# Row scan: transposes in two row tiles of 64 rows

### What does this kernel compute?

```python
# layer 0: group norm, then the 32 x 32 lowest Fourier modes mixed by W, inverse transform, residual
x = x + irfft2(pad(einsum('bxyc,xycd->bxyd', rfft2(gn(x))[:, :32, :32], W)))

# layer 1: group norm, then a scan over the 512 rows, residual
rows = transpose(gn(x), (1, 0, 2, 3))
def step(carry, row):                # carry: (8, 512, 32)
    r = relu(conv_row(row + carry) + b)   # 5 taps along the row, 32 -> 32 channels
    return r, r
x = x + transpose(scan(step, 0, rows), (1, 0, 2, 3))
```

### What was edited?

Each transpose of a 128 x 128 block becomes two, of 64 rows by 128 columns each, on the two row halves of TensorE, and each half writes its own bank. In the transposes of relu the second group uses the halves the other way round for the banks, and waits on a semaphore (rt_first) that the first group's last transpose raises; the banks ps6 and ps7 are freed together, as are ps2 and ps3 of x1's transposes. The normalise instructions go by bank, and for pairs 2 and 3 they are split in two halves. The layout of x1 and the places of images in the output rows follow; the stores of images 4 to 7 go out as two DMAs of two rows each in place of one of four.

```diff
--- before.py
+++ after.py
@@ -169,7 +169,7 @@
         x_in = [region(64 + 16 * s, 16).rearrange("p (b h n) -> p b h n", b=B, h=CH) for s in range(2)]
 
 
-        x1 = [region(16 * s, 16).rearrange("p (g h q b n) -> p g h q b n", g=G, h=CH, q=2, b=BG) for s in range(4)]
+        x1 = [region(16 * s, 16).rearrange("p (h q g b n) -> p h q g b n", h=CH, q=2, g=G, b=BG) for s in range(4)]
         out_rows_sb = [region(149 + 16 * s, 16).rearrange("p (b h n) -> p b h n", b=B, h=CH) for s in range(2)]
 
 
@@ -211,6 +211,7 @@
         xin_in = [sem(f"xin_in{s}") for s in range(2)]
         vc_in = [sem(f"vc_in{s}") for s in range(4)]
         idft_begun, conv_begun = sem("idft_begun"), sem("conv_begun")
+        t_begun, rt_begun, rt_first = sem("t_begun"), sem("rt_begun"), sem("rt_first")
         y_done, x1_done, t_done, gx_done = sem("y_done"), sem("x1_done"), sem("t_done"), sem("gx_done")
         u_done, conv_done, r_done, rt_done = sem("u_done"), sem("conv_done"), sem("r_done"), sem("rt_done")
         out_done = sem("out_done")
@@ -222,6 +223,7 @@
                 eng.wait_ge(s, value)
 
         XT_USE = 16 * HH
+        STORED = 16 * (BG + 2 * BG)
 
         def turn_modes(eng, b, written, count, read):
 
@@ -326,9 +328,14 @@
             def store_chunk(c, c_slot):
                 sp.wait_ge(out_done, 8 * c + 8)
                 sp.wait_ge(norm1_ready, 1)
-                for b in range(B):
+                for b in range(BG):
                     sp.dma_start(out_rows[b, :, bass.ds(CH * c, CH), :], out_rows_sb[c_slot][:, b]
                                  ).then_inc(stored[c_slot], 16)
+                for b in range(BG, B):
+                    for odd in range(2):
+                        held = 3 * BG - 1 - b if odd else b
+                        sp.dma_start(out_rows[b, :, bass.ds(CH * c + odd, CH // 2, 2), :],
+                                     out_rows_sb[c_slot][:, held, odd::2]).then_inc(stored[c_slot], 16)
 
 
 
@@ -359,7 +366,7 @@
             for s in range(4):
                 store_chunk(CHUNKS - 4 + s, s % 2)
             for s in range(2):
-                sp.wait_ge(stored[s], 128 * (CHUNKS // 2))
+                sp.wait_ge(stored[s], STORED * (CHUNKS // 2))
 
 
         @block.gpsimd
@@ -529,17 +536,19 @@
                         if half == 1:
                             ins.then_inc(y_done, 1)
 
-            def transpose_x1(n, slot, pair, k):
-                wait(pe, gx_done, 2 * (n - 1) + k + 1)
+
+            def transpose_x1(n, slot, pair):
+                wait(pe, gx_done, 2 * n)
+                pe.sem_inc(t_begun, 1)
                 g, a = divmod(pair, 2)
-                if k == 1 and g == 1:
-                    a = 1 - a
-                for h in range(k, CH, 2):
+                for h in range(CH):
+                    held = 1 - a if g == 1 and h % 2 == 1 else a
                     for qh in range(2):
-                        at = P * (2 * (h // 2) + qh)
-                        last = nc.tensor.transpose(ps[2 + k][:, at:at + P],
-                                                   x1[slot][:, g, h, qh, 2 * a:2 * a + 2, :].rearrange("p b n -> p (b n)"),
-                                                   ident)
+                        at = 64 * (2 * h + qh)
+                        for jh in range(2):
+                            rows = slice(64 * jh, 64 * jh + 64)
+                            v = x1[slot][rows, h, qh, g, 2 * held:2 * held + 2, :].rearrange("p b n -> p (b n)")
+                            last = nc.tensor.transpose(ps[2 + jh][:, at:at + 64], v, ident[rows, rows])
                 last.then_inc(t_done, 1)
 
             def moving(g, m):
@@ -566,23 +575,31 @@
                         if m == 2:
                             last.then_inc(conv_done, 1)
 
+
             def transpose_r(t, t_slot, g):
                 pe.wait_ge(r_done, 2 * t + g + 1)
-                wait(pe, out_done, 2 * (t - 1) + g + 1)
-                order = -1 if g == 1 and t_slot % 2 == 0 else 1
-                bank = ps[6 + g][:, :].rearrange("p (a b q n) -> p a b q n", a=2, b=2, q=2)
+                if g == 0:
+                    wait(pe, out_done, 2 * t)
+                else:
+                    pe.wait_ge(rt_first, t + 1)
+                pe.sem_inc(rt_begun, 1)
                 for a in range(2):
+                    held = 1 - a if g == 1 and t_slot % 2 == 1 else a
                     for qh in range(2):
                         at = P * (2 * a + qh)
-                        last = nc.tensor.transpose(bank[:, a, ::order, qh, :], r[g][t_slot % 2][:, at:at + P], ident)
-                last.then_inc(rt_done, 1)
+                        to = 64 * (2 * (2 * g + held) + qh)
+                        for bank in range(2):
+                            half = bank ^ g
+                            rows = slice(64 * half, 64 * half + 64)
+                            last = nc.tensor.transpose(ps[6 + bank][:, to:to + 64], r[g][t_slot % 2][rows, at:at + P],
+                                                       ident[rows, rows])
+                last.then_inc(rt_first if g == 0 else rt_done, 1)
 
             def prep_t(n, s):
                 slot, pair = s // 4, s % 4
                 if pair == 0:
                     pe.wait_ge(x1_done, 2 * n + 8)
-                for k in range(2):
-                    transpose_x1(n, slot % 4, pair, k)
+                transpose_x1(n, slot % 4, pair)
 
             pe.wait_ge(v_copied_act, V_ACT * 8)
             pe.wait_ge(v_copied_dve, V_DVE * 8)
@@ -674,19 +691,26 @@
                 else:
 
                     act.wait_ge(u_done, 2 * t + g + 3)
-                wait(act, rt_done, 2 * (t - 2) + g + 1)
+                wait(act, rt_done, t - 1)
                 nc.scalar.activation(r[g][t_slot % 2], ps[4 + g][:, :], ACT.Relu, bias=bias[:, 0:1]).then_inc(r_done, 1)
 
             def normalise(n, s):
                 slot, pair = s // 4, s % 4
                 if pair == 0:
                     wait(act, u_done, 2 * n - 8)
-                for k in range(2):
-                    x = 1 if k == 1 and pair >= 2 else 0
-                    act.wait_ge(t_done, 2 * n + k + 1)
-                    nc.scalar.activation(gx[slot % 2][:, pair, k::2], ps[2 + k][:, :].rearrange("p (h n) -> p h n", h=2),
-                                         ACT.Identity, scale=norm[:, 0, x, pair:pair + 1],
-                                         bias=norm[:, 1, x, pair:pair + 1]).then_inc(gx_done, 1)
+                act.wait_ge(t_done, n + 1)
+                for jh in range(2):
+                    to = gx[slot % 2][:, pair].rearrange("p h (q j) -> p h q j", q=2)[:, :, :, 64 * jh:64 * jh + 64]
+                    bank = ps[2 + jh][:, :].rearrange("p (h q j) -> p h q j", h=CH, q=2)
+                    if pair < 2:
+                        nc.scalar.activation(to.rearrange("p h q j -> p (h q) j"), bank.rearrange("p h q j -> p (h q) j"),
+                                             ACT.Identity, scale=norm[:, 0, 0, pair:pair + 1],
+                                             bias=norm[:, 1, 0, pair:pair + 1]).then_inc(gx_done, 1)
+                    else:
+                        for x in range(2):
+                            ins = nc.scalar.activation(to[:, x::2], bank[:, x::2], ACT.Identity,
+                                                       scale=norm[:, 0, x, pair:pair + 1], bias=norm[:, 1, x, pair:pair + 1])
+                        ins.then_inc(gx_done, 1)
 
             act.wait_ge(norm1_ready, 1)
             act.wait_ge(bias_in, 64)
@@ -893,7 +917,7 @@
                     dve.wait_ge(xin_in[slot % 2], 128 * (slot // 2 + 1) + 256 * it)
                 dve.wait_ge(y_done, 2 * n + g + 1)
                 src = x_in[slot % 2][:, BG * g:BG * (g + 1), :, C * q:C * (q + 1)].rearrange("p b h c -> p h b c")
-                dst = x1[slot % 4][:, g, :, q // 2, :, C * (q % 2):C * (q % 2) + C]
+                dst = x1[slot % 4][:, :, q // 2, g, :, C * (q % 2):C * (q % 2) + C]
                 y = ps[g][:, :].rearrange("p (b h c) -> p h b c", b=BG, h=CH)
                 if g == 0:
                     nc.vector.tensor_tensor(dst, y, src, ALU.add).then_inc(x1_done, 1)
@@ -912,15 +936,14 @@
                     gx[slot % 2][:, 2 * g:2 * g + 2, row, :].rearrange("p a (q j) -> p a q j", q=2),
                     ALU.max, ALU.add).then_inc(u_done, 1)
 
-            def add_r(t, s, it, g):
+            def add_r(t, s, it, k):
                 slot, row = s // 4, s % 4
-                if row == 0 and g == 0:
-                    wait(dve, stored[slot % 2], 128 * (slot // 2) + 256 * it)
-                dve.wait_ge(rt_done, 2 * t + g + 1)
-                order = -1 if g == 1 and row % 2 == 1 else 1
-                v = x1[slot % 4][:, g, row, :, ::order, :]
-                dst = out_rows_sb[slot % 2][:, BG * g:BG * (g + 1), row, :].rearrange("p b (q n) -> p q b n", q=2)
-                bank = ps[6 + g][:, :].rearrange("p (b q n) -> p q b n", b=BG, q=2)
```

(6 more changed lines are left out.)

### Where does the old version spend its time?

The page is one execution under the profiler, slowest core; times in us unless marked ns, Lnnn a source line. Parts: engine busy times, 40 slices in busy tenths (PEclk is TensorE's granted clock), DMA queues, the critical chain, the costliest instruction groups (busy, mean ns, idle before and its releaser), DMA issues.

```text
span 3954.5 us, 89342 instructions
## 1 busy us (share of the span) xinstructions
PE 3669.4 (93%) x29964; PEld 1879.8 (48%) x29964; DVE 2545.4 (64%) x4789; ACT 1932.7 (49%) x3588; POOL 56.5 (1%) x96
## 2 busy tenths in 40 slices
PE   6889888837669999999999999999999999999998
PEld 2333333336635555555555555555555555555554
DVE  4555555507247777777777777777777777777775
ACT  4555555444434444444444444444444444444444
POOL 1000000100000000000000000000000000000000
PEclk9999999958879999999999999999999999999999
DMA  9999899946877777777777777777777777777674
GB/s 364 367 367 374 351 368 361 269 66 143 183 203 206 202 204 202 204 201 204 201 205 201 204 201 205 201 205 200 205 200 206 200 206 200 206 199 207 199 204 128
DMA packets 1275410, 891.95 MB, mean 226 GB/s; under 512 B 109872, under 2 KB 1223984, under 8 KB 1242288
## 3 DMA queue, kind: packets, MB, share of 16 engines
q1 hardware_dynamic: 1272192, 887.02, 74.2%
q0 software_dynamic: 3120, 3.76, 0.3%
HBM read 584.43 MB, written 306.18 MB: 225 GB/s over the span
## 4 chain that ended last, share of the span: by engine, by line
PE 80%; DMA 12%; SPq 5%; DVE 2%; issue 1%; ACT 0%; ACTq 0%; DVEq 0%
PE ps L564 34%; PE ps L577 13%; PE ps L527 13%; PE ps L540 11%; DMA arena<-in_x_dram 10%; PE ps L410 7%; SPq L289 1%; SPq L305 1%; SPq L254 1%; SPq L323 1%; PE ps L482 1%; PE ps L499 1%; DMA row_spectra<-arena 1%; DVE arena L758 1%; PE ps L433 0%
## 5 line engine op out<-in xcount | busy, mean ns | idle before, releaser
L564 PE MATMUL ps<-arena,conv_w 64*64 64x512 f32 x12288 | 1417.1, 588 | 1.5 <-issue 1.0
L678 ACT ACTIVATE arena<-ps,bias 128x512 f32<-128x512 f32 x1024 | 688.3, 688 | 1437.6 <-DVE arena L910 1435.3
L910 DVE SCALAR_TENSOR_TENSOR arena<-ps,neg_bias,arena 128x512 f32<-128x512 f32 x1022 | 720.2, 746 | 639.2 <-PE ps L564 639.2
L564 PEld LDWEIGHTS ps<-arena,conv_w 64*64 64x64 f32 x12288 | 481.4, 132 | 839.5 <-issue 834.5
L687 ACT ACTIVATE arena<-ps,norm 128x512 f32<-128x512 f32 x1024 | 738.1, 775 | 52.4 <-PE ps L540 52.3
L924 DVE TENSOR_TENSOR arena<-ps,arena 128x512 f32<-128x512 f32 x1024 | 654.2, 680 | 3.3 <-PE ps L577 3.3
L577 PEld LDWEIGHTS ps<-tables,arena 128*128 128x128 f32 x4096 | 438.4, 141 | 416.6 <-issue 415.9
L527 PE MATMUL ps<-arena,tables 64*64 64x512 f32 x4096 | 562.2, 619 | 37.7 <-DVE arena L902 35.0
L410 PE MATMUL ps<-arena,tables 128*64 128x512 f32 x2048 | 493.1, 634 | 110.8 <-DMA arena<-in_x_dram 110.8
L632 ACT ACTIVATE arena<-arena 128x512 f32<-128x512 f32 x640 | 409.3, 645 | 323.7 <-DMA arena<-in_x_dram 317.3
L577 PE MATMUL ps<-tables,arena 128*128 128x128 f32 x4096 | 559.5, 280 | 0.4 <-DVE arena L924 0.4
(11 more groups left out here) (69 smaller groups left out, 899.6 us busy)
## 6 DMA issues: line engine op xcount, KB each, us to landing
arena<-in_x_dram SPq DMA_DIRECT2D x256, 1024.0 KB, 9.1
arena<-in_x_dram SPq DMA_DIRECT2D x1024, 256.0 KB, 4.4
out_dram<-arena SPq DMA_DIRECT2D x1024, 256.0 KB, 3.5
row_spectra<-arena SPq DMA_DIRECT2D x16, 2048.0 KB, 22.2
arena<-row_spectra SPq DMA_DIRECT2D x128, 256.0 KB, 3.5
arena<-in_L_conv_W_dram SPq DMA_DIRECT2D x32, 128.0 KB, 4.5
arena<-modes_out SPq DMA_DIRECT2D x32, 128.0 KB, 4.2
modes_out<-arena SPq DMA_DIRECT2D x8, 256.0 KB, 6.2
```

Source lines behind the costliest of these rows:

```text
L564: last = nc.tensor.matmul(ps[4 + g][to:to + 64, :], conv[rows, m, :], moving(g, m)[rows], start=(m == 0), stop=(m == 2))
L678: nc.scalar.activation(r[g][t_slot % 2], ps[4 + g][:, :], ACT.Relu, bias=bias[:, 0:1]).then_inc(r_done, 1)
L910: nc.vector.scalar_tensor_tensor(u[g][:, :, :, 1:P + 1], ps[4 + g][:, :].rearrange("p (a q j) -> p a q j", a=2, q=2), neg_bias[:, 0:1], gx ...
```

### What were the times without the change?

| what | before |
|---|---|
| median of 3 runs | 3953.46 us |
| the profiled execution's own time | 3956.14 us |
| its span | 3954.5 us |
| TensorE matmul busy (PE) | 3669.4 us, 93% |
| VectorE busy (DVE) | 2545.4 us, 64% |
| ScalarE busy (ACT) | 1932.7 us, 49% |
| L564, convolution, PE | 1417.1 us, 12288 instructions |
| L577, transposes of relu, PE | 559.5 us, 4096 |
| L540, transposes of x1, PE | 532.9 us, 4096 |
| L527, column inverse transform, PE | 562.2 us, 4096 |
| chain that ended last | PE 80%, DMA 12% |

### Did it help?

New time over old: 1.0081, so slower.

The changed kernel took 3984.62 us (median of 4 runs, 3980.25 to 3988.63) against 3951.81 us for the kernel before in the same rounds: ratio 1.0081, 95% interval 1.0061 to 1.01. It is slower by about 33 us.

The account below looks back on a forecast made before the run. TensorE was taken to bound the scan at 5.50 us a row; transposes cut to about 0.95 us, plus 0.3 us added and some lost overlap, gave 5.05. Saving 0.45 times 512 rows, 230 us, it forecast 3725 us, range 3640 to 3970.

Parts of the forecast that it names:

- The row on TensorE: Scan step on TensorE: side-by-side halves cut transposes from 0.93 + 0.97 to about 0.95 us; step 5.50 to 5.05 us.
- a drain: Between the groups of relu transposes on TensorE: an added cost put at 0.2 us a step, priced by no row.
- the allowance for lost overlap: TensorE's transposes: pairs doubted to reach 0.055 us, so a step of 5.05 us instead of 4.85 to 5.0.
- The second relu as the next bound: Second group's relu, ending about 2.3 us after the convolution: that group's next convolution cannot start earlier.
- The 2.1 us foreseen for that stretch: TensorE's filler between two convolutions: claimed to fall from 2.81 to about 2.1 us.
- VectorE, ScalarE and the stores stay inside the row: VectorE's about 4 us, ScalarE's two more normalise instructions every second step, four further stores per four rows: hidden in the step.
- another 0.1 for twice as many instructions: TensorE's transposes in each step: doubling the instructions adds 0.1 us, beside the drain.
- The rival named for the other side: TensorE's weight loads keep 0.11 us per pair: transposes still 1.9 us, 0.2 added a step, 4055 us; chance of slower 0.23.
- the 230 forecast: Whole scan: 0.45 us less per row times 512 rows, a gain of 230 us.

### Why was the prediction wrong?

**The cause of the measured outcome.** TensorE's loop body of 16 rows grew from 1698 to 2221 instructions, because each transpose became two, and the body is then fetched anew in every iteration: between 1890 and 2470 us the instruction queue moved nothing before the change and 65 packets after it. At each of the loop's 29 jumps back TensorE stood idle for 3.2 to 4.9 us, until 1.7 to 2.0 us after an instruction packet had landed. The convolution behind one such gap took 4.74 us for 2.76, at a granted clock of 0.66 over 5 us. With smaller hold-ups elsewhere in the iteration this cost 7.9 us per 16 rows on average and outweighed the 7.0 us that the faster rows gave (16 x (5.495 - 5.06)). Two runs show it. The kernel before with nothing added but 8 semaphore increments per row on TensorE, which nobody waits for, took 4102.1 us against 3949.99, with ordinary rows unchanged at 5.49 us and the gap in one of 16. The changed kernel with TensorE alone looping over 64 rows took 3872.68 us, its large gaps 64 rows apart.

On this the Trainium skill, "Runtime: NRT & Kernel Launch", section "Instruction fetch mechanics", says that TensorE's instruction memory holds 128 KiB or 2048 instructions and is refilled in blocks of 16 KiB. It says too that a taken branch whose target is not in the current window of two such blocks makes the engine wait for a DMA. The trace agrees on the blocks (5.57 MB in 340 packets is 16 KiB each) and on the wait, but not on a window of two blocks, which would be 512 instructions by the same section: a body of 1698 ran without a fetch. Nor is the size of 2048 met exactly: a body of 1826 was fetched again. The same section calls the fetch of straight code mostly hidden; with a loop of 64 rows some rows away from the jump still took 5.2 to 9.4 us, and each longer stall there ended 1.2 to 1.7 us after a packet had landed, so here it was not wholly hidden.

**The row on TensorE: right in size, in part by luck.** The prediction said that TensorE sets the row's time without a gap and that halves on both row tiles run side by side, so that the two groups of transposes take about 0.95 us, with 0.3 us added for a drain and for issue. Doubting a perfect overlap, it put a row at 5.05 us. Ordinary rows measured 5.06 us: 2.69 of convolution, 0.84 of relu transposes, 0.62 of x1's transposes and 0.91 of column transform. The transposes together took 1.46 us and not 1.25; the allowance for lost overlap, 0.2 us for which nothing had been measured, made up for it. The transposes of x1 came down from 0.97 to 0.62 us, those of relu only from 0.93 to 0.84: the wait between the two groups, priced at 0.2 us by guess, stands against most of what the halves give there. Timeline of the kernel after, the second group's weight loads, 0.22 us behind the end of the first's, and ScalarE's relu and the convolutions of two rows:

```profile
2604.64 0.35 PEld L594 LDWEIGHTS ps<-tables,arena 64*128 64x128 f32 x8 [0.22 <-issue]
...
2605.10 1.34 ACT L695 ACTIVATE arena<-ps,bias 128x512 f32<-128x512 f32 x2 [2.49 <-DVE arena L934]
...
2606.47 2.88 PE L573 MATMUL ps<-arena,conv_w 64*64 64x512 f32 x24
...
2610.06 1.34 ACT L695 ACTIVATE arena<-ps,bias 128x512 f32<-128x512 f32 x2 [2.27 <-DVE arena L934]
...
2611.65 2.76 PE L573 MATMUL ps<-arena,conv_w 64*64 64x512 f32 x24
```

**The second relu as the next bound: close, but it did not bind.** The relu of the second group was to end 2.3 us after the convolution and hold up that group's next one. In the two rows shown it ends at 2606.44 and 2611.40, 0.03 and 0.25 us before the next convolution starts, and its own group's first matmul comes about 0.43 us later still. The profile shows no wait of TensorE on ScalarE in the loop: what lies between two convolutions, 2.37 us in both rows, is TensorE's own 0.84 + 0.62 + 0.91. The 2.1 us foreseen for that stretch was too low.

**VectorE, ScalarE and the stores stay inside the row: borne out.** No new wait on them appears. The gap moved when TensorE's loop alone was lengthened to 64 rows, although their programs and the stores stayed as they were.

**The step that failed** is the term "another 0.1 for twice as many instructions": it counted the doubled instructions as a cost of issuing inside the row, and the forecast multiplied one row's gain by 512. Inside the row that cost is hardly to be seen. In the loop it measured 7.9 us per 16 rows, 0.49 us per row, more than the whole gain of 0.44. The rival named for the other side, that weight loads keep their pace and the kernel takes 4055 us, did not happen: 16 loads and matmuls of x1 took 0.62 us where 8 had taken 0.97. Its sum also counted the drain and the doubled instructions at 0.2 us a row, where the forecast had put them at 0.3; with 0.3 it comes to about 4107 us.

### What carries over to other kernels?

Before splitting instructions in an unrolled loop, count the engine's instructions in the loop body, weight loads and float32's second pass included: past a size (here between 1698 and 1826), every iteration pays a stall at the jump back, however good the rows are. A loop whose instruction queue is quiet in the profile can be pushed over that edge by instructions that cost nothing themselves. Where a kernel slows down though its ordinary steps got faster, look for the one step per iteration that is twice as long, and at the bytes of the instruction queue. A longer loop has fewer jumps but does not end the fetching: with TensorE's loop over 64 rows the change was worth 77 us (3872.68 against 3949.99), a third of the 230 forecast.

### What did the runs show of the hardware?

- A loop body of 1826 instructions on TensorE is fetched again in each iteration, one of 1698 is not. In the changed kernel the jump cost 5.6 to 7.7 us with 16 rows in the body, 8.9 to 10.7 us with 32 (two packets waited for), 3.7 to 7.3 us with 64.
- TensorE went on 1.7 to 2.0 us after the instruction packet at a jump had landed; in straight code with a loop of 64 rows, 1.2 to 1.7 us after.
- After 3.2 us of idle TensorE the granted clock was 0.66 over a stretch of 5 us, and the convolution in it took 4.74 us for 2.76, about 2 us more at the jump.
- Semaphore increments among matmuls were free in themselves where at most two stood together (the convolution stayed at 2.76 us with 8 per row), and stretched it to 4.50 us where six or seven did (32 per row).
- Two row tiles of 64 rows with float32 transposes do work side by side: 16 halves in 0.62 us against 8 whole ones in 0.97.
